# Loading each image once and splitting it on chip in an embedding and MoE kernel

### What does this kernel compute?

```python
patches = _patchify(x)                        # (16, 196, 768)
out = jnp.einsum('bnp,pd->bnd', patches, W) + b
out = jnp.concatenate([cls_tok, out], axis=1) + pos_embed
basin = basin_coords[token_ids]               # (16, 512, 64)
emb = jnp.einsum('bsk,dk->bsd', basin, proj_w)
rms = jnp.sqrt(jnp.mean(emb * emb, axis=-1, keepdims=True) + EPS)
h = jnp.concatenate([out, emb / rms * norm_w], axis=1)
h = h + attention(layernorm(h))               # untouched by the change
h = h + moe_ffn(layernorm(h))                 # untouched by the change
```

### What was edited?

Each image is loaded once, on 48 partitions (0 to 47 or 64 to 111). ScalarE rounds it to an fp32r lead on the same 48 partitions of `split`, and VectorE writes the rest to the other 48; partitions 48 to 63 meet zero rows of the matrix. The matrix is split in the same way into lead (columns 0 to 191) and rest (192 to 383), with its rows twice, and lies in the tiles of the down-projection weights, whose two pieces are therefore split last. A product is then 112x98 by 112x384 in fp32r, 32 per image. VectorE adds the two halves of the result in two steps. The image lead and rest become new bodies at the head of the lists of ScalarE and VectorE.

```diff
-        img = [sb(f"img{n}", [96, SIDE, SIDE * PX]) for n in range(4)]
-        tokw = sb("tokw", [96, 8, D])
+        img = [sb(f"img{n}", [KP, SIDE, SIDE * PX]) for n in range(2)]
+        split = [sb(f"split{n}", [KP, SIDE, SIDE * PX], F32R) for n in range(2)]
+        tokw = [t[0:KP, :].rearrange("p (j n) -> p j n", j=8) for t in (W["dn_a"], W["dn_b"])]
...
-        ps_img = [pb(f"ps_img{n}", [P, 512]) for n in range(2)]
+        ps_img = [pb(f"ps_img{n}", [P, 2, 512]) for n in range(2)]
...
-        ps_emb = [pb(f"ps_emb{n}", [P, 2, 512]) for n in range(2)]
+        ps_emb = pb("ps_emb", [P, 2, 512])
...
+        def half(b):
+
+            return slice(64 * (b % 2), 64 * (b % 2) + 3 * PX)
...
-                    sp.wait_ge(s_pmm, done2(c - 4))
-                for s in range(2):
-                    for ch in range(3):
-                        q = (3 * s + ch) * PX
-                        src = I["x"][bass.ds(c, 1), ch, :, :].rearrange("b (n i) w -> (b i) n w", i=PX)
-                        n = SIDE * PX - 8 * s
-                        sp.dma_start(img[b][q:q + PX, :, 0:n], src[:, :, 8 * s:8 * s + n]).then_inc(s_img[b], 16)
+                    sp.wait_ge(s_ilo, done2(c - 4))
+                for ch in range(3):
+                    q = 64 * (b % 2) + ch * PX
+                    src = I["x"][bass.ds(c, 1), ch, :, :].rearrange("b (n i) w -> (b i) n w", i=PX)
+                    sp.dma_start(img[b // 2][q:q + PX, :, :], src).then_inc(s_img[b], 16)
...
+            for n in range(2):
+                act.wait_ge(s_raw[n], 96)
+                nc.scalar.activation(tokw[n][:, :, 0:D], tokraw[n][0:KP, :, :], ACT.Copy).then_inc(s_tokh, 1)
+            act.wait_ge(s_tok, 2)
             load(0)
             load(1)
...
+            def image_lead(c, b, r):
+                act.wait_ge(s_img[b], 48 * r + 48)
+
+                act.wait_ge(s_pmm, free2(c))
+                if isinstance(c, int) and c == 0:
+                    act.wait_ge(s_splz, 2)
+                nc.scalar.activation(split[b % 2][half(b), :, :], img[b // 2][half(b), :, :], ACT.Copy).then_inc(s_ihi, 1)
...
-            pipeline(act, B, 2, [(4, store_text), (1, basin_columns), (1, store_patches), (2, squares), (0, leads)], peel=len(pieces) // 2)
-            lead(len(pieces) - 1)
+            pipeline(act, B, 4, [(0, image_lead), (4, store_text), (1, basin_columns), (2, store_patches), (2, squares), (0, leads)], peel=2)
+            act.wait_ge(s_pmm, done2(B - 1))
+            for n in range(len(pieces) - 2, len(pieces)):
+                lead(n)
...
+            def image_rest(c, b, r):
+                dve.wait_ge(s_ihi, done2(c))
+                nc.vector.tensor_tensor(split[b % 2][half(b + 1), :, :], img[b // 2][half(b), :, :],
+                                        split[b % 2][half(b), :, :].bitcast(F32), ALU.subtract).then_inc(s_ilo, 1)
+
+            def add_position(c, b, r):
                 dve.wait_ge(s_pmm, done2(c))
...
-            pipeline(dve, B, 2, [(3, stage_text), (0, stage_patches), (0, rests), (2, mean_square)], peel=len(pieces) // 2)
-            rest(len(pieces) - 1)
+            pipeline(dve, B, 4, [(0, image_rest), (3, stage_text), (1, add_position), (2, mean_square), (0, rests), (1, add_rest)], peel=2)
+            for n in range(len(pieces) - 2, len(pieces)):
+                rest(n)
...
             def patches(c, b, r):
-                pe.wait_ge(s_img[b], 96 * r + 96)
+                pe.wait_ge(s_ilo, done2(c))
 
                 pe.wait_ge(s_pst, free2(c))
                 for g in range(2):
-                    for j in range(8):
-                        px = img[b][:, 7 * g:7 * g + 7, :].rearrange("p n (w j) -> p n w j", j=PX)[:, :, :, j]
-                        last = nc.tensor.matmul(ps_img[b % 2][0:98, g * D:(g + 1) * D], px, tokw[:, j, :],
-                                                start=j == 0, stop=j == 7)
+                    for j in range(PX):
+                        px = split[b % 2][:, 7 * g:7 * g + 7, :].rearrange("p n (w j) -> p n w j", j=PX)[:, :, :, j]
+                        last = nc.tensor.matmul(ps_img[b % 2][0:98, g, 0:2 * D], px, tokw[j // 8][:, j % 8, :],
+                                                start=j == 0, stop=j == PX - 1)
                 last.then_inc(s_pmm, 1)
...
-            pipeline(pe, B, 4, [(0, patches), (0, projection), (1, basin_transposes), (2, embed)])
+            pipeline(pe, B, 4, [(0, projection), (0, patches), (1, basin_transposes), (2, embed)])
```

More of the change, by code:

```diff
@@ L15 @@
 B, T, D = 16, 709, 192
+KP = 112
 DA, DB = 128, D - 128
@@ L110, in prepare @@
         basinT = [sb(f"basinT{n}", [P, 2, P]) for n in range(2)]
-        sq = [sb(f"sq{n}", [P, 4, D]) for n in range(2)]
+        sq = sb("sq", [P, 4, D])
         ssq = [sb(f"ssq{n}", [P, 4]) for n in range(2)]
@@ L120, in prepare @@
         one1 = sb("one1", [1, 1])
-        ps_img = [pb(f"ps_img{n}", [P, 512]) for n in range(2)]
+        ps_img = [pb(f"ps_img{n}", [P, 2, 512]) for n in range(2)]
         ps_tT = [pb(f"ps_tT{n}", [P, 512]) for n in range(2)]
-        ps_emb = [pb(f"ps_emb{n}", [P, 2, 512]) for n in range(2)]
+        ps_emb = pb("ps_emb", [P, 2, 512])
         s_raw = [sem(f"raw_in{n}") for n in range(2)]
+        s_rawz = sem("raw_cleared")
+        s_splz = sem("split_cleared")
         s_hi = sem("hi_done")
         s_lo = sem("lo_done")
-        s_tokw = sem("tokw_in")
+        s_tokh = sem("tokw_lead")
+        s_tok = sem("tokw_done")
+        s_ihi = sem("image_lead")
+        s_ilo = sem("image_rest")
+        s_psa = sem("patch_lead_added")
         s_small = sem("small_in")
@@ L190, in prepare @@
                            W["gu_b"], slice(e0 * 2 * HE, (e0 + 4) * 2 * HE)))
[L191 to L194, removed]
         pieces.append(([(lambda r: r[:, 0:HS], sg[0:DA, :]), (lambda r: r[:, HS:2 * HS], su[0:DA, :])],
@@ L201, in prepare @@
                        halves("sdn"), None))
-        raw_count = [[0, 0]]
+        pieces.append(([(lambda r: r[:, :].rearrange("p (e n) -> p e n", e=NE), wd[0:DA, :, :])],
+                       halves("dn_a"), None))
+        pieces.append(([(lambda r, q=q: r[q:q + DB, :].rearrange("p (e n) -> p e n", e=NE), wd[DA:D, :, :]) for q in (0, 64)],
+                       halves("dn_b"), None))
+        raw_count = [[96, 96]]
         for n, (dmas, _, _) in enumerate(pieces):
@@ L208, in prepare, with twice @@
         tokw_v = I["L0_tok_W"].rearrange("(i s j c) d -> s c i j d", i=PX, s=2, c=3)
+        tokraw = [r[:, :].rearrange("p (j d) -> p j d", j=8) for r in raw]
+        def half(b):
+            return slice(64 * (b % 2), 64 * (b % 2) + 3 * PX)
+        def twice(b, r):
+            return 2 * r + b // 2
         pos = I["L0_tok_pos_embed"]
@@ L212, in _ @@
         def _(sp):
+            sp.wait_ge(s_rawz, 2)
             for s in range(2):
-                for c in range(3):
-                    q = (3 * s + c) * PX
-                    sp.dma_start(tokw[q:q + PX, :, :], tokw_v[s, c]).then_inc(s_tokw, 16)
+                for q in (0, 64):
+                    for c in range(3):
+                        sp.dma_start(tokraw[s][q + c * PX:q + (c + 1) * PX, :, :], tokw_v[s, c]).then_inc(s_raw[s], 16)
             def small():
@@ L258, in _ @@
         def _(pool):
+            for n in range(2):
+                nc.gpsimd.memset(raw[n][32:64, :], 0.0).then_inc(s_rawz, 1)
+            for n in range(2):
+                nc.gpsimd.memset(split[n][32:64, :, :].bitcast(F32), 0.0).then_inc(s_splz, 1)
+            pool.wait_ge(s_rawz, 2)
+            pool.wait_ge(s_splz, 2)
             nc.gpsimd.memset(zeros[:, :], 0.0).then_inc(s_zero, 1)
@@ L329, in leads @@
             def leads(c, b, r):
-                if isinstance(c, int) and c < len(pieces) - 1:
+                if isinstance(c, int) and c < len(pieces) - 2:
                     lead(c)
+            act.sem_inc(s_ihi, 2)
+            def image_lead(c, b, r):
[4 more added lines that the diff above has]
+                nc.scalar.activation(split[b % 2][half(b), :, :], img[b // 2][half(b), :, :], ACT.Copy).then_inc(s_ihi, 1)
             def basin_columns(c, b, r):
@@ L337, in basin_columns @@
                 act.wait_ge(s_emb, free2(c))
-                nc.scalar.activation(basinT[b][:, :, :], ps_tT[b][:, 0:2 * P].rearrange("p (j n) -> p j n", j=2), ACT.Copy).then_inc(s_bTc, 1)
+                nc.scalar.activation(basinT[b % 2][:, :, :], ps_tT[b % 2][:, 0:2 * P].rearrange("p (j n) -> p j n", j=2), ACT.Copy).then_inc(s_bTc, 1)
             def squares(c, b, r):
@@ L344, in squares @@
                 for j in range(4):
-                    last = nc.scalar.activation(sq[b][:, j, :], ps_emb[b][:, j % 2, j // 2 * D:(j // 2 + 1) * D],
-                                                ACT.Square, accum_out=ssq[b][:, j:j + 1])
+                    last = nc.scalar.activation(sq[:, j, :], ps_emb[:, j % 2, j // 2 * D:(j // 2 + 1) * D],
```

(50 more changed lines are left out.)

### Where does the old version spend its time?

One profiled execution on the slowest core, in us unless ns is written; L12 is line 12 of the kernel. 1 busy time (PEld: TensorE's weight loads), 2 busy tenths in 40 slices (PEclk: granted clock), 3 DMA queues, 4 the chain that ended last, 5 costly groups with the idle time before them and its releaser, 6 DMA issues. The chain is left out here.

```text
span 1780.4 us, 38716 instructions
## 1 busy us (share of the span) xinstructions
PE 1600.2 (90%) x9318; PEld 1360.2 (76%) x9319; DVE 954.8 (54%) x3525; ACT 801.1 (45%) x2131; POOL 661.3 (37%) x953
## 2 busy tenths in 40 slices
PE   3768489969999999995499999999979999999997
PEld 3657443665666666664499999999969999999997
DVE  1132301233446556453566666666657777777776
ACT  0122212224455555551277777777733443443442
POOL 2346300000555555555333333333334444443441
PEclk9868755556668778785699999999989999999999
DMA  9999500562334444342132332322233333333332
GB/s 170 186 218 208 136 0 0 141 190 67 128 123 152 139 141 153 129 145 87 47 89 88 88 88 88 88 88 88 84 90 98 106 101 102 106 99 103 104 99 62
DMA packets 212082, 196.87 MB, mean 111 GB/s; under 512 B 28382, under 2 KB 204428, under 8 KB 212044
## 3 DMA queue, kind: packets, MB, share of 16 engines
q1 hardware_dynamic: 169420, 141.57, 30.3%
q0 software_dynamic: 19712, 38.30, 7.1%
q10 hardware_dynamic: 22912, 16.55, 4.1%
HBM read 110.05 MB, written 86.27 MB: 110 GB/s over the span
## 5 line engine op out<-in xcount | busy, mean ns | idle before, releaser
L1594 POOL DMA_INDIRECT yy<-ys,sluc x180 | 189.8, 1054 | 79.6 <-issue 43.0
L923 POOL DMA_INDIRECT xs<-x2r,slu x180 | 177.2, 984 | 57.8 <-issue 57.8
L1618 ACT ACTIVATE sgs<-ps_g 128x512 f32<-128x512 f32 x135 | 80.8, 598 | 261.0 <-PE ps_u L38 261.0
L1293 POOL TENSOR_TENSOR xs<-xt,xs 128x64 fp32r<-128x64 f32 x188 | 61.3, 326 | 283.3 <-ACT xs L1346 283.3
L1723 PE MATMUL ps_d<-sdn,ph 128*128 128x384 f32 x540 | 157.5, 359 | 1.8 <-DVE oo L1681 1.8
L38 PE MATMUL ps_gu<-gu_a_hi,xc 128*128 x376 | 142.9, 380 | 0.0
L1725 PE MATMUL ps_d<-sdn,pl 128*128 128x192 f32 x540 | 135.5, 251 | 0.0
L453 PE MATMUL ps_img<-tokw,img 96*98 96x192 f32 x512 | 110.1, 383 | 26.5 <-DMA img<-in_x 26.5
L453 PEld LDWEIGHTS ps_img<-tokw,img 96*98 96x98 f32 x512 | 102.4, 264 | 35.0 <-DMA img<-in_x 25.0
L38 PE MATMUL ps_xT<-ident_r,xs 128*128 128x128 f32 x564 | 100.3, 287 | 29.4 <-POOL xs L1294 20.3
L1663 DVE TENSOR_TENSOR pm<-sgs,ps_u 128x512 f32<-128x512 f32 x135 | 92.8, 687 | 61.7 <-ACT sgs L1618 60.2
(11 more groups left out here) (288 smaller groups left out, 4906.6 us busy)
## 6 DMA issues: line engine op xcount, KB each, us to landing
xt<-xs SPq DMA_DIRECT2D x188, 96.0 KB
ys<-y SPq DMA_DIRECT2D x188, 96.0 KB, 1.6
img<-in_x SPq DMA_DIRECT2D x48, 196.0 KB
img<-in_x SPq DMA_DIRECT2D x48, 189.0 KB
h<-hbuf SPq DMA_DIRECT2D x45, 192.0 KB, 2.7
kqvo<-kqvo SPq DMA_DIRECT2D x45, 192.0 KB
h<-h2s SPq DMA_DIRECT2D x45, 192.0 KB, 2.8
h2c<-h SPq DMA_DIRECT2D x45, 192.0 KB, 2.4
```

The source lines that it names most:

```text
L923: nc.gpsimd.indirect_dma_start(scratch["xs"], bass.IndirectOffsetOnAxis(ap=slu[b][:, j:j + 1], axis=0), x2r[b][:, j // 2, :], None).then_i ...
L1293: eng.tensor_tensor(split[:, D:2 * P], whole[:, DA:D], lead[:, DA:D], ALU.subtract)
L1594: nc.gpsimd.indirect_dma_start(yy[b][:, j, :], None, scratch["ys"], bass.IndirectOffsetOnAxis(ap=slu[b][:, j:j + 1], axis=0)).then_inc(s_y ...
L1618: nc.scalar.activation(sg[m][:, :], ps_g[m][:, :], ACT.Silu).then_inc(s_sg, 1)
```

### How fast was the old version?

| what | value |
|---|---|
| median of three runs | 1760.18 us |
| span of the profiled execution | 1780.4 us |
| PE, DVE, ACT, POOL busy over the span | 90%, 54%, 45%, 37% |
| first and last start of a patch product record | 24.2 us, 191.6 us |
| first issue of the next stage | 207.82 us |
| image loads | 48 of 196.0 KB and 48 of 189.0 KB |

### What happened to the run time?

Slower: a run takes 7.1% more time than it did.

The changed kernel takes 1883.2 us (median of four runs, 1875.25 to 1895.74) against 1758.34 us (four runs of the kernel before, 1750.55 to 1761.75). The ratio is 1.0714, with a 95% interval of 1.0636 to 1.0793: it is slower by 7%. Any kernel here can also fall into a slower state at a lower granted clock, and the medians and ratios of this document leave such executions out.

What follows compares the result with a forecast made beforehand. The prediction took transfers to bind the first stage before, and an unoverlapped split-and-product chain after. Its terms put the stage end near 321 us against 207.8, 113 us more; it settled on 100 more: 1860 us, range 1825 to 1892.

Steps and rivals of the forecast that it cites:

- its sum: First stage: start near 30 us, 7 steps of 19.2, 8 of 16.7, then product, text and late pieces; end near 321 us.
- The transfers: First stage until about 165 us: transfers bind it, DMA share 1.14; the change halves the image bytes.
- The late period: Late first-stage steps: product 7.4, transpose to squares 2.6, lead 2.9, rest 3.5 us, unoverlapped; 16.7 us with handovers.
- The early steps: First seven steps: weight lead (1.48 us) and issue of the next piece (1.2 us or more) join the chain; about 19.2 us.
- Start and tail: First product near 30 us; after the last one starts, 7.4 us product, about 8 us text, 8 us late down-projection pieces.
- the 100 us more: Whole kernel: slowdown settled on, between 113 us from the sum and about 80 us if the product ran at 5.4 us.
- The way to the other side: First stage: split overlaps the product, period near 9 us, stage loses some 10 us, time 1750 us; faster given chance 0.05.
- the period of 9 us: First-stage step time, near 9 us, if the split did overlap the product.

### Why was the prediction right, and where its sum was off?

The prediction was 1860 us, with a range of 1825 to 1892 us, slower at a chance of 0.92; 1883.2 us lies inside.

**The main cause of the measured outcome is the order of the bodies in the in-order lists of ScalarE and VectorE.** The change puts two steps between an image's arrival and its product, the rounded lead (2.8 us on ScalarE) and the rest (3.4 us on VectorE). They stand in the lists one step too late: both engines first wait at text bodies (squares and mean square) that need TensorE's projection, which TensorE issues behind the product of the image before. So from the third image on split and product do not overlap, though there are two split buffers, and a late step takes 17.0 us. With nothing changed but the two lists of lags, so that lead and rest run one step ahead, the stage ended at 248.86 us instead of 324.75 us and the kernel took 1800.11 us instead of 1883.2 us. That is 75.9 of the 116.9 us by which the change had lengthened the stage; of the other 41.0 us about 12 lie before the first product, 17 between the first and the last, and 12 behind it. With ScalarE's list alone moved, the stage ended at 286.19 us. With the rest computed twice in the changed kernel, a step grew by 3.3 us, nearly all of the added 3.42 us.

The same rule stands in the Trainium skill, "PSUM — Partial Sum Buffer", section "Engine vs sequencer instructions": the queues of ScalarE, VectorE and GpSimd are strict FIFO. The trace agrees: ScalarE waited 12.05 us at the text copy of the transposes with the next image lead further down its list.

**The transfers.** The step that said they bind the first 165 us before, and would no longer, held: the DMA share of the stretch from 75 to 95 us went from 1.14 to 0.49, and TensorE, which had waited 26.5 us for images, waits for none. Images loaded once are a real saving of transfer time, but it lies beside the path once the split chain is the longer one.

**The late period.** This is the time from one product to the next in the late steps, added up from product, transposes to squares, lead and rest. Predicted 16.7 us, measured 17.03 us. The terms were 7.4 (product), 2.6 (transposes to squares), 2.9 (lead) and 3.5 us (rest); they measured 8.05, 2.7, 2.81 and 3.42 us. The product was mis-sized, and the reason given for it was wrong too: I took the old 7.46 us as a pace set by strided weight loads, whereas in the kernel before the same 32 records take 5.79 us where the granted clock is 1.00. The first line gives a stretch, the busy times of PE, PEld, DVE, ACT and POOL, the granted clock, the DMA share and GB/s; the second a start and a duration:

```profile
155.00:195.00 40.00, 36.48 (x227) 33.49 (x226) 10.98 (x33) 10.45 (x54) 25.89 (x31) 1.00 0.97 166
163.74 5.79 PE L453 MATMUL ps_img<-tokw,img 96*98 96x192 f32 x32
```

After the change TensorE idles for 7.8 us before each late product. In the late step from 237.2 us on, the first 16 products then take 0.32 us each at a granted clock of 0.51 (1.2 GHz, 237.2 to 242.4 us), the other 16 take 0.18 us each at 1.00 (2.4 GHz, 242.4 to 245.2 us). By this estimate the idling costs about 2.3 us per step (8.05 - 5.79) on top of the 6.2 us of the split. That 7.4 us came within 0.7 us of 8.05 us is therefore partly luck. The rows of before and after agree with the Trainium skill, "TensorE: Matmul & The Clock Gate", section "What's actually happening", which says that the low clock is the default and that activity releases it.

**The early steps.** Seven steps of 19.2 us each were predicted, a late step plus the split of a piece of expert weights (1.48 us) and the issue of the next piece's load (1.2 us), which add up to 19.4 us. The products of the first and the eighth image start at 38.0 and 152.3 us, 16.3 us apart per step. Two things were wrong: the first two splits run back to back, before any text body stands in their way (rests at 34.50 and 39.74 us), and issuing the next weight piece does not delay the lead. ScalarE's sequencer issued from 106.97 to 109.43 us, beside the squares and the weight lead; the weight lead ended at 109.67 us and the image lead began at 109.69 us. Only the weight lead itself, 1.5 us, is in the chain, and from the third to the eighth image the rests are 18.3 us apart ((148.79 - 57.34)/5). Together this made the loop 258.6 us instead of the 275 us of the sum.

**Start and tail.** Both were taken too short, which made up for the loop. The first product starts at 38.0 us, not 30: matrix load, matrix split on two engines, then the constants that the matrix split pushes back, then an image lead that starts only at 31.58 us, behind the store of the class row, whose issue holds ScalarE's sequencer for 7.57 us. The tail behind the last product is 28.2 us, not 16: the last text steps take 5.9 us each, since with a single projection tile each projection waits for the staging of the one before, and the two late down-projection pieces, the second of which is loaded only once the split of the first begins, take 10.4 us (314.35 to 324.75 us). The stage end of the sum, 321 us, is close to 324.75 us by luck: 8 us too little at the start and 12 us at the tail stand against 17 us too much in the loop; and the 100 us more that the prediction settled on, to allow for a product of 5.4 us, was further from the 124.9 us measured than the sum's own 113 us.

**The way to the other side.** As the strongest way to another outcome, the prediction said that if the split overlapped the product, the kernel would take 1750 us. The runs do not bear that out: with the split ahead it takes 1800.11 us, and with, besides, the two additions that empty the product's PSUM tile directly behind the rest and the staging of the text ahead of it 1795.2 us, still 1.0167 of the kernel before. In that last run the stage ends 31.2 us later than before: 13.4 us of it is start (37.6 against 24.2 us), about 12 us tail and about 6 us loop. The step behind the 1750 us that failed first is the period of 9 us. The start and tail would have been enough to undo the gain: 37.6 us, 15 periods of 9 us, a product of 5.8 us and 28.2 us of tail give an estimated stage end of 207 us, no earlier than the 207.82 us before. Each move met the next wait of the same kind (the second addition behind the mean square, the projection behind the staging, the staging behind the root on GpSimd), and the period stayed at 11.3 to 11.5 us, while the kernel before staged its last six images 7.6 us apart (156.09 to 193.88 us). How far below 11.3 us an order without such waits would come is open; no such run was made.

### What carries over to other kernels?

A new step between a load and its consumer needs a place in every in-order queue that it enters: write out, for one steady step, which body each engine is blocked at when the new step's input is ready, and put the new body ahead of every wait that hangs on the consumer of the step before. Here a second buffer gave no overlap by itself; the lags in the lists did. Where a wait is taken away and the time does not move, read who waits now before adding work or removing it: here three waits in turn held the same 11.4 us.

### What did the runs show of the hardware that was not expected?

- A fp32r product of 112x98 by 112x384 and a float32 record of 96x98 by 96x192 take the same time in the same state of the clock: eight of the former in 1.44 us (242.38 to 243.82 us, 0.18 us each), 32 of the latter in 5.79 us (0.18 us each). The change of precision with doubled width and doubled count made the patch product no shorter.
- GpSimd's small operations stretch while VectorE runs the image rest, and end with it or within 1 us of its end. The inverse root (128x4) takes 1.03 us in the kernel before:

```profile
121.72 1.03 POOL L299 TENSOR_TENSOR rinv<-msq,neghalf 128x4 f32<-128x4 f32 x1 [7.20 <-DVE msq L421]
```

In the changed kernel it mostly begins under a rest and takes 3.4 us (the median of 16). The timeline of the kernel after:

```profile
284.85 3.42 DVE L455 TENSOR_TENSOR split<-img,split 48x3136 fp32r<-48x3136 f32 x1 [2.21 <-ACT split L369]
285.73 3.46 POOL L322 TENSOR_TENSOR rinv<-msq,neghalf 128x4 f32<-128x4 f32 x1
```

The rest ends at 288.27 us, the root at 289.19 us, 0.92 us later: as if it had started only then. The Trainium skill, "SBUF — State Buffer", section "SBUF: two separate sides", says that a VectorE operation with two SBUF inputs and a GpSimd operation that reads SBUF take a shared port pair in turn, each for a whole instruction; these rows agree.
